# Cell counts through ScalarE and GpSimd, and every other payload on GpSimd, in the index setup of a graph network

## The edit

In `p_rank` ScalarE takes the totals out of PSUM, scaled by 0.25; GpSimd rounds them (adding and subtracting 2^23), subtracts the group counts after the scan, and splits the sum in halves. Scan and sum stay on VectorE, the scan put after the fourth pick of the set before, the sum after the last one; some tiles get a second buffer. In `p_perm` GpSimd makes the payload of every odd chunk, with a fourth payload buffer.

```diff
--- before.py
+++ after.py
@@ -460,10 +460,14 @@
         MSK, LBI = XR[:, 0:W], XR[:, W:2 * W]
         SUM = XR[:, 2 * W:3 * W]
         SP2 = [XR[:, 3 * W + W * i:4 * W + W * i].bitcast(BF16).rearrange("p (k a) -> p k a", k=2) for i in range(2)]
-        CTI = GF[:, 2548:2548 + W].bitcast(I32)
+
+        NGR = float(2 ** 23)
+        CTQ = [GF[:, 2548:2548 + W], p.tile([128, W])[:]]
+        LBQ = [LBI, p.tile([128, W])[:]]
+        cq, rd, sc_, lq, su, sp = (p.sem(k) for k in ("cq", "rd", "sc", "lq", "su", "sp"))
         LOWF = p.tile([128, 128])
-        oh, tt, rk, ga, gs, sm, sl, dv, g, lb, st = (p.sem(k) for k in (
-            "oh", "tt", "rk", "ga", "gs", "sm", "sl", "dv", "g", "lb", "st"))
+        oh, tt, rk, sm, sl, dv, g, lb, st = (p.sem(k) for k in (
+            "oh", "tt", "rk", "sm", "sl", "dv", "g", "lb", "st"))
         sets = [list(range(c, min(n, c + k5))) for c in range(0, n, k5)]
 
         @p.on("gpsimd")
@@ -475,9 +479,38 @@
             e.affine_select(out=LOWF[:], in_=LOWF[:], compare_op=ALU.is_gt, fill=0.0, base=0,
                             pattern=[[1, 128]], channel_multiplier=-1).then_inc(g, 1)
 
+            def groups(q):
+
+                if q >= len(sets):
+                    return
+                m = 98 * len(sets[q])
+                c = CTQ[q % 2][:, 0:m]
+                e.wait_ge(cq, q + 1)
+                e.tensor_scalar(c, c, 0.375, NGR, ALU.add, ALU.add).then_inc(rd, 1)
+                e.wait_ge(rd, 2 * q + 1)
+                e.tensor_scalar(NGA[:, W * q:W * q + m], c, NGR, None, ALU.subtract).then_inc(rd, 1)
+
+            def pieces(q):
+
+                m = 98 * len(sets[q])
+                e.wait_ge(rd, 2 * q + 2)
+                e.wait_ge(sc_, q + 1)
+                e.tensor_tensor(LBQ[q % 2][:, 0:m], LBQ[q % 2][:, 0:m], NGA[:, W * q:W * q + m], ALU.subtract).then_inc(lq, 1)
+                e.wait_ge(su, q + 1)
+                if q >= 2:
+                    e.wait_ge(sm, sets[q - 2][-1] + 1)
+                e.tensor_scalar(SP2[q % 2][:, 0, 0:m], SUM[:, 0:m], 0.0, None, ALU.add).then_inc(sp, 1)
+                e.wait_ge(sp, 2 * q + 1)
+                e.tensor_tensor(SP2[q % 2][:, 1, 0:m], SUM[:, 0:m], SP2[q % 2][:, 0, 0:m], ALU.subtract).then_inc(sp, 1)
+            groups(0)
+            for q in range(len(sets)):
+                pieces(q)
+                groups(q + 1)
+            e.wait_ge(sp, 2 * len(sets))
+
         @p.on("sync")
         def _(e):
-            e.wait_ge(gs, 5 * len(sets))
+            e.wait_ge(rd, 2 * len(sets))
             e.dma_start(nid.rearrange("(o k) -> o k", o=1), NGA[0:1, :]).then_inc(st, 16)
             e.wait_ge(dc, 1)
             e.dma_start(dgd.rearrange("(w n) -> w n", n=128), DT_[0:98, :]).then_inc(st, 16)
@@ -485,12 +518,25 @@
 
         @p.on("scalar")
         def _(e):
+            def quarter(q):
+
+                if q >= len(sets):
+                    return
+                m = 98 * len(sets[q])
+                e.wait_ge(tt, sets[q][-1] + 1)
+                if q >= 2:
+                    e.wait_ge(rd, 2 * q - 2)
+                e.activation(CTQ[q % 2][:, 0:m], PS[:, q % 2, 0:m], ACT.Copy, scale=0.25).then_inc(cq, 1)
             for c in range(n):
+                if c % k5 == 2:
+                    quarter(c // k5)
                 if c >= 2:
                     e.wait_ge(sgf[0], c - 1)
                 for t in range(TS_):
                     k = e.activation(SG[c % 2][:, t, :], IO[:], ACT.Sign, bias=LOB[:, CT * c + t:CT * c + t + 1])
                 k.then_inc(sg, 1)
+            if len(sets[-1]) < 3:
+                quarter(len(sets) - 1)
             e.wait_ge(sgf[1], n)
             e.activation(SX, PS[:, 4, 0:98], ACT.Copy, scale=0.5)
             e.activation(SX2, PS[:, 5, 0:98], ACT.Copy).then_inc(sx, 1)
@@ -503,8 +549,6 @@
             e.tensor_copy(LOWB, LOWF[:]).then_inc(lb, 1)
             e.tensor_tensor(GD[:, 1:128], ID[:, 1:128], ID[:, 0:127], ALU.subtract)
             e.tensor_tensor(GD[:, 0:1], ID[:, 0:1], ID[:, 127:128], ALU.add).then_inc(gd, 1)
-            gl = chain(e, gs)
-
             def hot(c):
                 if c >= 2 * k5:
                     e.wait_ge(sgf[1], c - 2 * k5 + 1)
@@ -536,41 +580,43 @@
                 e.tensor_reduce(LP[:, CT * c:CT * c + CT], PS[:, 6 + c % 2, 0:14 * CT].rearrange("p (t a) -> p t a", a=14),
                                 AX, ALU.add).then_inc(sl, 1)
 
-            def begins(q):
+            def scan(q):
                 m = 98 * len(sets[q])
-                ng = NGA[:, W * q:W * q + m]
-                e.wait_ge(tt, sets[q][-1] + 1)
-                gl(e.tensor_scalar(CTI[:, 0:m], PS[:, q % 2, 0:m], 3.0, None, ALU.add))
-                gl(e.tensor_scalar(CTI[:, 0:m], CTI[:, 0:m], 2, None, ALU.arith_shift_right))
-                gl(e.tensor_copy(ng, CTI[:, 0:m]))
-                gl(e.tensor_tensor_scan(LBI[:, 0:m], MSK[:, 0:m], ng, 0.0, ALU.mult, ALU.add))
-                gl(e.tensor_tensor(LBI[:, 0:m], LBI[:, 0:m], ng, ALU.subtract))
+                e.wait_ge(rd, 2 * q + 2)
+                if q >= 2:
+                    e.wait_ge(su, q - 1)
+                e.tensor_tensor_scan(LBQ[q % 2][:, 0:m], MSK[:, 0:m], NGA[:, W * q:W * q + m], 0.0, ALU.mult, ALU.add
+                                     ).then_inc(sc_, 1)
+
+            def sums(q):
+                m = 98 * len(sets[q])
+                e.wait_ge(lq, q + 1)
                 e.wait_ge(rk, sets[q][-1] + 1)
-                if q >= 2:
-                    e.wait_ge(sm, sets[q - 2][-1] + 1)
-                e.scalar_tensor_tensor(out=SUM[:, 0:m], in0=LBI[:, 0:m], scalar=4.0, in1=PS[:, 2 + q % 2, 0:m],
-                                       op0=ALU.mult, op1=ALU.add).then_inc(ga, 1)
-                e.wait_ge(ga, 3 * q + 1)
-                e.tensor_copy(SP2[q % 2][:, 0, 0:m], SUM[:, 0:m]).then_inc(ga, 1)
-                e.wait_ge(ga, 3 * q + 2)
-                e.tensor_tensor(SP2[q % 2][:, 1, 0:m], SUM[:, 0:m], SP2[q % 2][:, 0, 0:m], ALU.subtract).then_inc(ga, 1)
-                e.wait_ge(ga, 3 * q + 3)
+                if q:
+                    e.wait_ge(sp, 2 * q)
+                e.scalar_tensor_tensor(out=SUM[:, 0:m], in0=LBQ[q % 2][:, 0:m], scalar=4.0, in1=PS[:, 2 + q % 2, 0:m],
+                                       op0=ALU.mult, op1=ALU.add).then_inc(su, 1)
             for c in sets[0]:
                 hot(c)
+            for c in sets[0]:
+                low(c)
+            scan(0)
+            sums(0)
             for q in range(len(sets)):
                 if q + 1 < len(sets):
                     for c in sets[q + 1]:
                         hot(c)
-                if q == 0:
-                    for c in sets[0]:
-                        low(c)
-                begins(q)
+                e.wait_ge(sp, 2 * q + 2)
                 for c in sets[q]:
                     pick(c, q)
                     if c:
                         picked(c - 1)
                     if c + k5 < n:
                         low(c + k5)
+                    if c == sets[q][3 % len(sets[q])] and q + 1 < len(sets):
+                        scan(q + 1)
+                if q + 1 < len(sets):
+                    sums(q + 1)
             picked(n - 1)
             e.wait_ge(sl, n)
             link = chain(e, dv)
@@ -609,7 +655,8 @@
             e.wait_ge(lb, 1)
             for q, s in enumerate(sets):
                 if q >= 2:
-                    e.wait_ge(ga, 3 * q - 5)
+                    e.wait_ge(cq, q - 1)
+                    e.wait_ge(su, q - 1)
                 for c in s:
                     o = 98 * (c % k5)
                     e.wait_ge(oh, c + 1)
@@ -741,16 +788,26 @@
         OH6 = [YT[:, y0 + 624 * i:y0 + 624 * i + 624].bitcast(BF16).rearrange("p (t k) -> p t k", k=96) for i in range(2)]
         y0 += 1248
         PAY = [YT[:, y0 + 624 * i:y0 + 624 * i + 624].bitcast(BF16).rearrange("p (t k f) -> p t k f", k=16, f=6)
-               for i in range(3)]
-        IOG, KI6 = YT[:, y0 + 1872:y0 + 2384], YT[:, y0 + 2384:y0 + 2480]
-        KIB = YT[:, y0 + 2480:y0 + 2528].bitcast(BF16)
-        assert y0 + 2528 <= NC - 5300
+               for i in range(4)]
+        y0 += 624
+        IOG, KI6 = GF[:, 0:512], GF[:, 512:608]
+        KIB = GF[:, 608:656].bitcast(BF16)
+        pg = p.sem("pg")
+        assert y0 + 1872 <= NC - 5300
         h6, py, ph, og, mp, mg, ev, io, eg, kb = (p.sem(k) for k in ("h6", "py", "ph", "og", "mp", "mg", "ev", "io", "eg", "kb"))
 
         @p.on("gpsimd")
         def _(e):
             e.iota(KI6, [[1, 16], [0, 6]], base=0, channel_multiplier=0, allow_small_or_imprecise_dtypes=True).then_inc(kb, 1)
             e.iota(IOG, [[1, 512]], base=0, channel_multiplier=0, allow_small_or_imprecise_dtypes=True).then_inc(io, 1)
+
+            fv = FLD.rearrange("p (c t f) -> p c t f", t=CT, f=6)
+            for c in range(1, n, 2):
+                if c >= 4:
+                    e.wait_ge(mp, c - 3)
```

(16 more changed lines are left out.)

## What the kernel has to compute

```python
edge_index = jnp.stack([src, dst])
x = x + _L0_gnn_ref(relu(layernorm(x)), edge_attr_128, ...)     # segment_sum by dst
x = x + _L1_gnn_ref(relu(layernorm(x)), edge_attr_128, src, dst, ...)  # softmax over dst, gather by src
x = x + _L2_gnn_ref(...)   # agg_fwd = segment_sum(w * x[col], row); agg_bwd = segment_sum(w * x[row], col)
x = x + _L3_gnn_ref(...)   # segment_sum(edge_weight * node[src], dst) / count, matmuls, layernorm, relu
```

## The kernel as it stood

| what | value |
|---|---|
| time, median of 3 runs | 8690.37 us (8688.8 to 8693.42) |
| profiled execution: time / span | 8695.24 us / 8693.5 us |
| 120 to 605 us of the span (rank's main loop): VectorE busy / TensorE busy / GpSimd busy, granted clock | 462.77 / 389.30 / 0 us, 0.92 |
| 655 to 950 us (perm): VectorE busy / TensorE busy / GpSimd busy, granted clock | 292.98 / 155.28 / 4.42 us, 0.50 |
| pick (L530) x121, mean | 1479 ns |
| hot (L512), low (L520), picked (L536), mean | 813, 548, 341 ns |
| perm's one-hots (L770, L765) and payload (L774) x121 each, mean | 1009, 792, 793 ns |
| GpSimd product or sum, 128x128 f32 (L2525) x121, mean | 427 ns |

### Its profile

How to read it: one execution, slowest core, us unless ns; L and a number is a source line. 1 busy time by engine, 2 the same in 40 slices (tenths; PEclk the granted TensorE clock), 3 DMA queues, 4 the chain that set the end, 5 groups by cost and what they waited for, 6 DMA issues and landing times. The chain is left out here.

```text
span 8693.5 us, 229605 instructions
## 1 busy us (share of the span) xinstructions
PE 6976.3 (80%) x60542; PEld 5807.2 (67%) x60851; DVE 6397.0 (74%) x20909; ACT 3235.2 (37%) x9379; POOL 4346.0 (50%) x5493
## 2 busy tenths in 40 slices
PE   5865577799968888888886988876988885997887
PEld 4755466656546666666676777765877774887775
DVE  7999888822267777777776777766777766887777
ACT  3533322233323333333333540005650005668991
POOL 0000377300057777777733557773557752556770
PEclk8985689999977777787788999998999996999996
DMA  0000366510034444444435877776777764777772
GB/s 23 2 2 1 82 139 140 138 38 30 30 87 107 106 107 106 106 106 107 106 119 187 289 260 208 208 189 203 277 267 205 208 180 154 280 283 216 208 208 96
DMA packets 645070, 1262.17 MB, mean 145 GB/s; under 512 B 126526, under 2 KB 183433, under 8 KB 644569
## 3 DMA queue, kind: packets, MB, share of 16 engines
q1 hardware_dynamic: 424337, 704.50, 24.7%
q0 software_dynamic: 199040, 544.46, 23.1%
q10 hardware_dynamic: 21452, 10.20, 0.4%
HBM read 780.96 MB, written 477.75 MB: 145 GB/s over the span
## 5 line engine op out<-in xcount | busy, mean ns | idle before, releaser
L1177 POOL DMA_INDIRECT GS<-t1d,KI x1564 | 1486.0, 950 | 1295.7 <-POOLq L141 816.8
L2442 DVE TENSOR_SCALAR AREA<-PS,IP 128x512 bf16<-128x512 f32 x1116 | 837.3, 751 | 216.8 <-PE PS L2452 110.4
L2464 PE MATMUL PS<-AREA 128*128 128x128 bf16 x13392 | 933.1, 220 | 65.0 <-POOL AREA L2422 55.3
L2464 PEld LDWEIGHTS PS<-AREA 128*128 128x128 bf16 x13392 | 842.0, 98 | 194.7 <-issue 64.4
L1069 PE MATMUL PS<-w,GS 128*128 128x128 f32 x6128 | 796.0, 283 | 173.3 <-DVE AREA L1014 68.4
L1069 PE MATMUL PS<-w,AREA 128*128 128x128 f32 x6048 | 812.5, 283 | 151.9 <-DVE w L971 58.8
L1069 PEld LDWEIGHTS PS<-w,GS 128*128 128x128 f32 x6128 | 728.6, 193 | 241.0 <-DVE w L971 158.4
L971 DVE TENSOR_TENSOR w<-PS,KI 128x512 f32<-128x512 f32 x964 | 666.4, 691 | 298.9 <-issue 278.2
L1069 PEld LDWEIGHTS PS<-w,AREA 128*128 128x128 f32 x6048 | 723.6, 191 | 240.8 <-DVE w L971 130.5
L2422 POOL TENSOR_TENSOR AREA<-AREA,w 128x192 int32<-128x192 int32 x1116 | 547.8, 504 | 612.6 <-PE PS L2464 319.2
L2404 ACT ACTIVATE GS<-PS 128x512 f32<-128x512 f32 x1116 | 666.4, 597 | 390.5 <-PE PS L2464 390.2
(11 more groups left out here) (420 smaller groups left out, 14390.5 us busy)
## 6 DMA issues: line engine op xcount, KB each, us to landing
xbuf<-GS SPq DMA_DIRECT2D x1116, 256.0 KB
XR<-in_edge_attr SPq DMA_DIRECT2D x780, 256.0 KB
pbuf<-AREA SPq DMA_DIRECT2D x482, 256.0 KB
GS<-t1d,KI POOLq DMA_INDIRECT x1564
AREA<-t2d ACTq DMA_DIRECT2D x121, 64.0 KB
GS<-xbuf,KI POOLq DMA_INDIRECT x484
keyd<-AREA POOLq DMA_INDIRECT x482
AREA<-xbuf,KI POOLq DMA_INDIRECT x480
```

The source lines that it names most:

```text
L1177: e.indirect_dma_start(GS[0:m, s, r, 0:wide], None, table, bass.IndirectOffsetOnAxis(ap=idx[0:m, c:c + 1].bitcast(U32), axis=0)).then_inc( ...
L2442: e.tensor_scalar(OHT[s % 3], PS[:, s % 3, :], IP[:, 0:1], None, ALU.is_equal).then_inc(oh, 1)
L2464: i = e.matmul(PS[:, 3 + s % 3, 128 * r:128 * r + 128], OHT[s % 3][:, 128 * r:128 * r + 128], WT[s][:, 128 * k:128 * k + 128], start=(k == ...
```

## Measured

About level: a run takes 0.42% more time than it did.

| | before | after |
|---|---|---|
| time, median | 8691.84 us (8688.29 to 8696.03, 8 runs) | 8728.3 us (8723.15 to 8734.95, 8 runs) |
| profiled execution, span | 8693.5 us | 8730.4 us |

The ratio is 1.0042 with a 95% interval of 1.0031 to 1.0053: the change makes the kernel 36.5 us slower. The forecast was 8758 us, with a range of 8665 to 8820 us.

The account below looks back on a forecast made before the run. The prediction took VectorE to bound both phases and charged it 0.8 of GpSimd's time: 8690 us plus 78 in perm minus 10 in rank gave about 8758 us, range 8665 to 8820.

Parts of the forecast that it names:

- That VectorE bounds both phases: Rank and perm: VectorE is busy 463 of 485 us and 293 of 295 us, while TensorE has slack.
- The perm term: Perm: a pair of chunks goes from 4.76 to 5.8 to 6.3 us, sixty times, plus 78 us.
- The estimate of the product's time: Perm: GpSimd's payload product of 1248 elements takes about 2.3 us, from 1.03 us for 512 and 0.43 for 128.
- The charge of 0.8 of the product's time: VectorE operations with two SBUF inputs lose 0.8 of GpSimd's time; 1.8 to 2.3 us a pair in perm.
- The rank term: Rank: GpSimd's disturbance of about 3 us a set against 3.5 saved: minus 10 us, 20 us either way.
- the charge of about 3 us a set: Rank: 0.8 of about 4 us for GpSimd's five 490-element operations, less what falls under picked.
- The saving itself: Rank: some 3.5 us of VectorE's 5.36 us between counts and first pick go, 24 times: 84 us.
- The sum: Whole kernel: 8690 + 78 - 10, about 8758 us; slower was given 0.75.
- The time without any disturbance: Whole kernel: if the engines did not disturb each other, 84 us in rank and 45 in perm go, near 8565 us.
- The other side: Both phases: a fifth of GpSimd's time charged, about 80 us given back, 8610 us; faster was given 0.18.

## Review

### Why the prediction was right

**Main cause.** The kernel became 36.5 us slower because the perm part of the change costs 82.0 us by itself and the rank part gives back 49.4 us. In perm, moving every other payload from VectorE to GpSimd takes 0.72 us of VectorE per pair of chunks and costs it 2.17 us. While GpSimd multiplies two SBUF tensors, a VectorE operation that takes both its inputs from SBUF hardly advances: a one-hot of 0.80 us took 2.97 us. With the perm part of the change alone the kernel took 8773.89 us against 8691.88 us. When GpSimd made the same product beside an unchanged VectorE program, for nobody, the kernel took 8822.49 us, which is 130.6 / 60 = 2.18 us for each product. With a fill of 2.18 us in its place, which reads nothing, it took 8690.67 us. The Trainium skill, page SBUF — State Buffer, section "Who interferes with whom", says that a VectorE instruction with two SBUF inputs contends with a GpSimd instruction that reads SBUF and not with one that only writes it, and that this contention is an exclusive lock. These runs agree: 130.6 us for sixty products that read, no change (8690.67 against 8691.88 us) for sixty fills that only write.

**That VectorE bounds both phases: right.** Its busy time was all of perm's loop before and after (288.17 of 288.20 us, 375.20 of 375.20 us) and 95 and 97% of rank's, and nothing behind the two phases moved by more than 3 us.

**The perm term, forecast plus 78 us: right, measured plus 82 us with the perm part alone (87 us by the length of the loop).** It was read from a place in layer 1 where GpSimd's product of 1.03 us ran over four VectorE operations and they took 1.90 us, where similar ones with an input in PSUM took 1.13 us. Taken alone, those two rows do not tell GpSimd's effect from that of the second SBUF input. Another row of the same phase does: the first time in that phase that these four operations run, before GpSimd has begun there, they take 1.14 us.

```profile
4447.38 1.14 DVE L2242 SCALAR_TENSOR_TENSOR w<-w 128x128 f32<-128x128 f32 x4
```

So 0.76 us of the 1.90 were GpSimd's, and the reading carried over from f32 to bf16. The estimate of the product's time, 2.3 us from GpSimd's 0.43 us for 128 and 1.03 us for 512 elements, also held. GpSimd's record of it is 3.02 us, but it starts at 847.63, inside a VectorE operation that runs to about 848.35, when the next one starts; 850.65, the record's end, less 848.35 is 2.30 us. That it stood still for the first 0.7 us is inferred from these times; no run isolates it. The charge of 0.8 of the product's time was a little low, 2.17 of about 2.3 us being 0.94 of it, and the upper end of the forecast, the whole product, was nearer. A pair of chunks was forecast at 5.8 to 6.3 us and took 6.20 us.

**The rank term, forecast minus 10 us: mis-sized; with the rank part alone the kernel was 49.4 us faster (8642.45 us).** The step that failed is the charge of about 3 us a set for GpSimd's five operations, 0.8 of an assumed 4 us. The lengthened VectorE operations (the one-hots hot from 813 to 1060 ns and low from 548 to 711 ns, 121 each) come to 50 us, 2.2 us in each set that shows the pattern. By the rows of a set, the two operations with two inputs cost 0.92 and 0.61 us, the three with one input 0.40, 0.14 and 0.14 us. Three of the five (those that cost 0.61, 0.14 and 0.14) were already started when VectorE came to picked, the sum of leftovers that reads PSUM; it takes 0.25 us from start to start and kept its length. With that added, an operation of two inputs takes about 0.9 us and one of one input about 0.4 us of time in which VectorE's two-input operations stand (an estimate from these rows): 3.0 us a set, less 0.75 us under picked. The forecast's 3.2 us for the five (0.8 of 4) was thus near; what it had too small is the part that runs under picked, 0.2 us a set where the rows show 0.75. GpSimd's own records, 253 us in that loop, are no measure of it: the record at 425.51 has 1.95 us and cost VectorE 0.40.

The forecast also left out the wait before the picked sums, which fell from 15.1 to 3.7 us. In the kernel before, in the set around 507 us, TensorE was idle for 3.37 us during the chain of eight operations; after it, its clock stood at the lower level of 1.2 GHz (0.50 granted from 507.1 to 510.3 us), and the 14 matmuls that picked waits for took 2.18 us. In the changed kernel the clock stood at 2.4 GHz from 122 to 538 us (1.00 granted), and 14 such matmuls took 1.35 us (at 423.58). That the shorter wait comes from this is read from the rows and not tried. The saving itself was sized well: 3.5 us a set was forecast; scan and sum now cost 1.09 and 0.57 us from start to start, so 5.36 less 1.66 is 3.7 us, 89 us in all. Of these 89 us, 50 went to the longer one-hots, and the shorter wait adds 11, which makes 50 us against 49.4 measured.

**The sum** was right in sign and 30 us too high, 8758 against 8728.3 us: perm was 4 us short by the run of that part alone, rank 39 us too dear, and the parts alone miss the two together by 4 us. That the two errors have opposite signs is luck, though a small one: rank's error alone would have left the sum inside the range too. The time without any disturbance was given as near 8565 us; 8690 less 84 and 45 is 8561 us, and nothing rests on it. The other side, a fifth of GpSimd's time charged and 8610 us, did not happen: perm's operations paid nearly all of it.

### What to carry to other kernels

Work that moves from a full VectorE to GpSimd was free here only where GpSimd read no SBUF (the fill), or while VectorE ran an operation that reads PSUM (0.25 us at a time under picked). Beside VectorE operations with two SBUF inputs, a GpSimd product of two SBUF tensors cost VectorE nearly its whole duration, in perm three times what was taken off. Ask of a move how long the operation reads on GpSimd, not whether GpSimd is idle. Rank shows when it pays all the same: a chain of dependent operations, five of them put on GpSimd and three of these with one input only, took 3.7 us off VectorE and put 2.2 us back. And time the parts of such a change apart: here one part alone is 0.57% faster and hides inside a sum that is 0.42% slower.

### What the runs showed of the hardware that was not expected

- The stop is nearly complete, not a share of a bandwidth: 2.18 us of VectorE for each product estimated at 2.3 us, by the runs of the product that nobody uses (130.6 us for sixty).
- Which VectorE operation is lengthened goes by the order, not by its length. The operation that runs when GpSimd's starts keeps its time, and the next with two SBUF inputs pays: in rank the 2548-element product kept 1470 ns because GpSimd's operations started with it or inside it and picked, which reads PSUM, followed. One GpSimd operation of one input and 490 elements was recorded at 3.22 us there, started at 414.33 with such a product beginning at 414.34; the low after it grew by 0.14 us. A record of GpSimd beside a busy VectorE is thus not its cost.
- GpSimd does not stop VectorE for the whole of a one-input operation: the hot that started at 426.08 grew by 0.40 us, while GpSimd's record ran on to 427.46. A product of two inputs did so for nearly all of its time (0.92 us of the 1.06 from 427.94 to 429.00).
- The clock granted to TensorE in rank's loop rose from 0.91 to 0.98 of 2.4 GHz on the mean, because it no longer fell to 1.2 GHz in most sets, after a chain of VectorE in which TensorE was idle for 3.37 us; and its busy time fell from 403.6 to 378.5 us with the same 6417 matmuls, after VectorE's chains of eight operations were gone from the loop. What part of rank's gain this is was not measured.
